# Low rows 320 words apart, and six buffers of marks in place of nine

**Trace summary.** The page is one execution under the profiler, slowest core; times in us unless marked ns, Lnnn a source line. Parts: engine busy times, 40 slices in busy tenths (PEclk is TensorE's granted clock), DMA queues, the critical chain, the costliest instruction groups (busy, mean ns, idle before and its releaser), DMA issues.

```text
span 555.6 us, 9447 instructions
## 1 busy us (share of the span) xinstructions
PE 542.0 (98%) x3406; PEld 492.8 (89%) x3406; DVE 356.1 (64%) x1438; ACT 360.7 (65%) x425; POOL 121.1 (22%) x135
## 2 busy tenths in 40 slices
PE   8999999999999999999999999999999999999991
PEld 7888888888888888888888999999999999999991
DVE  2898989867676776699788850056204565248666
ACT  3655657565656555677786784586656867667874
POOL 4740202020202010122397630031003021022111
PEclk9999999999999999999999999999999999999997
DMA  8979999989989887500014577768787776876681
GB/s 298 406 267 384 408 350 377 411 323 323 360 316 365 339 322 285 191 1 1 1 42 192 223 262 279 289 231 319 287 281 265 287 276 262 297 281 251 249 320 38
DMA packets 22719, 148.07 MB, mean 267 GB/s; under 512 B 2448, under 2 KB 2960, under 8 KB 6288
## 3 DMA queue, kind: packets, MB, share of 16 engines
q1 hardware_dynamic: 22384, 147.07, 70.3%
q10 hardware_dynamic: 288, 0.39, 0.3%
HBM read 143.26 MB, written 4.19 MB: 265 GB/s over the span
## 4 chain that ended last, share of the span: by engine, by line
PE 84%; DVE 9%; POOL 3%; issue 1%; DMA 1%; ACT 0%; POOLq 0%; SPq 0%; DVEq 0%
PE banks L492 36%; PE banks L517 17%; PE banks L519 16%; PE banks L538 5%; PE banks L474 5%; PE banks L539 5%; POOL feats L250 2%; DVE nodes L679 2%; DVE nodes L703 2%; DVE stats L672 1%; DMA wide<-in_x_cols_dram 1%; POOL mx_norm L236 1%; PE banks L575 1%; DVE moments L675 0%; POOL roots L236 0%
## 5 line engine op out<-in xcount | busy, mean ns | idle before, releaser
L492 PE MATMUL banks<-feats,ring 128*128 128x512 f32 x1024 | 241.5, 394 | 0.0
L492 PEld LDWEIGHTS banks<-feats,ring 128*128 128x128 f32 x1024 | 191.3, 188 | 38.7
L652 DVE TENSOR_SCALAR_CACHE_REDUCE marks<-raw 128x512 uint8<-128x512 f32 x256 | 160.5, 682 | 42.7 <-ACT ring L322 33.3
L517 PE MATMUL banks<-feats,ring 128*128 128x260 f32 x768 | 182.7, 284 | 0.4 <-DVE nodes L662 0.4
L519 PE MATMUL banks<-feats,ring 128*128 128x256 f32 x768 | 182.0, 279 | 0.0
L322 ACT ACTIVATE ring<-marks 128x2048 fp32r<-128x2048 uint8 x64 | 122.6, 1916 | 79.5 <-PE banks L492 79.5
L322 ACT ACTIVATE ring<-raw 128x2048 fp32r<-128x2048 f32 x64 | 121.4, 1909 | 59.9 <-PE banks L519 53.3
L519 PEld LDWEIGHTS banks<-feats,ring 128*128 128x128 f32 x768 | 145.8, 190 | 0.1
L517 PEld LDWEIGHTS banks<-feats,ring 128*128 128x128 f32 x768 | 144.2, 188 | 0.9 <-issue 0.8
L846 DVE SCALAR_TENSOR_TENSOR x1T_sb<-wide 128x256 f32<-128x256 f32 x32 | 13.5, 421 | 76.5 <-ACT wide L378 76.3
L538 PE MATMUL banks<-feats,ring 128*128 128x260 f32 x224 | 53.1, 283 | 0.0
(11 more groups left out here) (174 smaller groups left out, 455.8 us busy)
## 6 DMA issues: line engine op xcount, KB each, us to landing
raw<-in_adj_cols_dram SPq DMA_DIRECT2D x112, 1024.0 KB, 5.4
raw<-in_adj_tail_dram SPq DMA_DIRECT2D x16, 1024.0 KB, 5.1
wide<-in_x_dram SPq DMA_DIRECT2D x4, 1024.0 KB, 8.2
wide<-in_x_cols_dram SPq DMA_DIRECT2D x7, 512.0 KB, 12.5
out_dram<-nodes SPq DMA_DIRECT2D x7, 512.0 KB, 10.4
wide<-in_x_cols_dram SPq DMA_DIRECT2D x2, 256.0 KB, 4.6
out_dram<-nodes SPq DMA_DIRECT2D x1, 384.0 KB, 2.4
w_sb<-in_w_dram ACTq DMA_DIRECT2D x1, 256.0 KB, 3.6
```

The lines of the kernel that those rows point to most:

```text
L492: last = pe.matmul(acc[:, i, :].rearrange("p (s f) -> p s f", s=2), ring[:, n % RING, c, i * P:(i + 1) * P], both[:, :, C * q + c, :], sta ...
L517: pe.matmul(acc[:, i, 0:G], columns, low[:, t, 0:G], start=(t == 0), stop=False)
L652: last = dve.tensor_scalar(marks[:, n % BYTES, c, :], raw[:, n % RAW, c, :], 0.0, None, ALU.not_equal, ALU.add, accum_out=deg_parts[:, C * ...
```

**Timings so far.**

| what | before |
|---|---|
| time, median of 3 runs | 557.17 us (557.12 to 557.2) |
| the profiled execution's own time | 557.4 us |
| its span | 555.6 us |
| mean granted TensorE clock | 0.993 |
| PE busy | 542.0 us (98%) |
| DVE busy | 356.1 us (64%) |
| ACT busy | 360.7 us (65%) |
| POOL busy | 121.1 us (22%) |
| DMA | 148.07 MB, mean 267 GB/s |
| chain that ended last | PE 84%, DVE 9%, POOL 3% |

**Task.**

```python
# layer 0
A = (adj != 0)
hidden = x @ W0 + b
x = layernorm(x + A @ hidden / A.sum(axis=0)[:, None])
# layer 1 (artan = arctanh(clip), tan = tanh)
mx = x @ W1
XW = tan(|mx| / |x| * artan(|x|)) * mx / |mx|
gamma = maximum(2 / (1 - sum(XW * XW)), 1e-15)
two_mean = (adj @ (gamma * XW)) / clamp_abs(adj @ (gamma - 1))
a_mean = two_mean / (1 + sqrt(maximum(1 - sum(two_mean * two_mean), 1e-10)))
AXW = tan(adj.sum(axis=1) * artan(|a_mean|)) * a_mean / |a_mean|
out = layernorm(x + expmap0(relu(logmap0(AXW))))
```

**Change tried.** The low rows lie 320 words (1,280 bytes) apart instead of 272 words (1,088 bytes). `feats` grows by 32 x 48 x 4 = 6,144 bytes per partition, and the ring of marks shrinks from nine chunks of 2,048 bytes to six, by the same amount. No instruction is added or taken away.

```diff
-BYTES = 9
+BYTES = 6
-LW = F + 16
+LW = F + 64
```

**Forecast.** The prediction took PE (TensorE) to bound the kernel where the change acts. It summed 557.2 + 7.5 (late marks) + 1.5 (clock) - 2 (aligned rows) = 564.2 us, range 560 to 567.5 us.

**After the run.** New time over old: 1.0150, so slower.

| what | before | changed |
|---|---|---|
| time, median of 4 runs | 557.18 us (557.12 to 557.22) | 565.62 us (565.4 to 565.87) |
| ratio, 95% interval | 1 | 1.0150 (1.0139 to 1.0162) |
| the profiled execution's own time | 557.4 us | 565.87 us |
| its span | 555.6 us | 564.0 us |
| mean granted TensorE clock | 0.993 | 0.986 |

The changed kernel is 8.4 us slower. First its page: busy time by engine, the chain that ended last by engine, and the costliest group of TensorE.

What follows compares the result with a forecast made beforehand.

Steps and rivals of the forecast that it cites:

- The bound: Where the change acts: PE bounds the kernel, its chain of waits one unbroken PE piece through layer 0, PE 98% busy.
- The late marks, 7.5 us: Between the layers: with six buffers chunk 63's mark waits for chunk 57's conversion, so first normalised rows start 7.5 us later.
- Where TensorE first waits: End of layer 0: PE stands after the first tile of chunk 56, at about 237, needing the normalised rows.
- Nothing caught up: From the stand to 296.8: VectorE's work runs without a gap and PE is full, so the whole +7.5 us stays.
- The clock, 1.5 us: After PE's stand of 7.5 us: granted clock falls to half, and PE loses 1.5 us until it rises again.
- The aligned rows, -2 us: Matmuls reading low rows: alignment gains 0 to 2 ns from each of 2,048, 2 us in all.
- The sum: Whole kernel: 557.2 plus 7.5 for late marks, plus 1.5 for the clock, minus 2 for aligned rows, gives 564.2 us.
- The way to a faster kernel: All matmuls: alignment removes 10 to 12 ns each, about 32 us, time near 534 us; chance of faster 0.12.

**Why the prediction was right in its direction and its size.**

The main cause, outright: with six buffers of marks VectorE can write the last chunk of marks only after ScalarE has converted chunk 57, and it then begins the work between the layers 7.7 us late. TensorE waits for that work. Cutting the buffers from nine to six alone, with the rows left where they were, took 566.1 us against 557.3 before.

- **The bound.** That TensorE bounds the kernel and one unbroken piece of matmuls leads to the middle: so it was. Between the layers, though, the chain lay on VectorE and GpSimd before the change and lies on TensorE after it, which is why TensorE's share of the chain rose from 84% to 94% and why its slow matmuls count there.
- **The late marks, 7.5 us.** Worked out as one hand-over: conversion of chunk 57 done at 234.85, marks done at 237.3, the first normalised rows at 243.9. The trace has 237.5 and 244.08, and the first transposes were 7.7 us late. The prediction's own steps (237.3, then 4.7, 0.2, 1.65 and 0.2 us) add up to 244.05 and not to its 243.9, so the term should have read 7.7 us. With seven buffers, where the hand-over comes one chunk earlier, the stand fell from 6.4 to 2.8 us and a later 0.6 us (time 562.0 us); with eight it was all but gone (557.8 us). A cost even per buffer would have given 562.8 and 560.0 us: eight buffers rule that out, and seven alone would not have.
- **Where TensorE first waits.** The prediction had it wait after the first tile of chunk 56, for normalised rows. It waited 6.42 us ahead of that tile, since VectorE's sums that free the accumulator also stand behind the last marks in VectorE's order. This moved the wait and hardly its sum.
- **Nothing caught up.** Nearly so: TensorE was 9.1 us late at its first product with W1, 8.5 us at the start of layer 1, and the span ended 8.4 us late. Of the 0.6 us, 0.4 are a wait at the start of layer 1 that the kernel before had and the changed one has not.
- **The clock, 1.5 us.** The prediction took it from the end of the kernel before, where the clock fell 3.6 us after the last matmul. In the changed kernel it fell 4.5 us after the last matmul before the stand of 6.4 us, and 1.2 GHz lasted 4.9 us into the work that followed. With idle matmuls in the stand, which kept 2.4 GHz throughout, the kernel took 564.7 us (one of four executions 567.9) instead of 565.6, and the two spans differ by 1.1 us. The term was right in kind and 0.4 us too large. The moment at which the clock rises varies: with six buffers alone one execution ran at half clock for 6.3 us after its restart and took 566.8 us.
- **The aligned rows, -2 us.** This is the step that failed. The prediction took 0 to 2 ns per matmul from the last tile, where low and high rows are read alone (120.0 and 119.7 ns). There it did come, as 1.2 ns per low matmul over 32 of them, and nowhere else. Over 55 chunks of layer 0 the matmuls took 226.7 ns before and after, and layer 1 took 239.3 us both times; with the full clock kept, 272 and 320 words gave 564.85 and 564.7 us. The gain is nil within the noise. The 1 ns on each of 2,048 matmuls that made the 2 us was not worked out from those rows, which differed by 0.3 ns.
- **The sum.** Foretold 7.5 + 1.5 - 2 = 7.0 us, measured 7.3 + 1.1 + 0 = 8.4 us. Two terms were 0.2 and 0.4 us too large, and the alignment did not give its 2 us, so the total came out 1.4 us too low and not 2 us: that much of its nearness is luck.
- **The way to a faster kernel.** It supposed that aligned rows would remove the time that each matmul takes beyond one column per 0.417 ns, and put that at 10 to 12 ns. It is 11.7 ns for the low matmuls of the last tile, 13.0 ns for the high ones, whose rows were aligned before the change too, and 13.4 ns at 512 columns. So the kernel before already spoke against this way, and with every row on a multiple of 256 bytes the 13.4 ns are still there.

**What to carry to other kernels.**

The depth of a ring of buffers need not show in the steady state. Look for the place where the producing engine has to finish early to take up its next job, count how many chunks ahead it must be there, and price each buffer by that hand-over: here nine and eight buffers were nearly equal, the next one cost 4 us and the one after it 4 us more. A stand of TensorE can cost more than its length: here the slow matmuls behind it added 1.1 us. Ask, too, which engine the chain will run over once the wait is there. Before trading buffers for alignment, compare the pace of the matmuls that read aligned and unaligned rows in the trace at hand.

**What the runs showed of the hardware.**

- Rows of fp32r that start on multiples of 4 bytes (261 words apart) are read more slowly: 232.4 ns for a matmul of 512 columns, half of them from such rows, against 226.7 ns with the rows 272 words (64-byte multiples) or 320 words (256-byte multiples) apart. The kernel took 572.7 us against 564.85 us with 272 words. The Trainium skill ("SBUF — State Buffer", "Operand start alignment") lets an operand of 4-byte elements start at any multiple of its element size and calls that a matter of legality, not speed; this run shows a price for it in speed. Row starts on multiples of 8, 16 or 32 bytes were not tried.
- With seven buffers of marks the granted clock fell from 2.4 to 1.2 GHz only after TensorE had worked again: it had stood for 2.8 us, and the fall came 0.8 us into the matmuls that followed and lasted 3.4 us. With 6.4 us of stand the fall came 4.5 us after the last matmul in one execution and 2.5 us in another; the clock was then at half for 4.9 us of the work behind the stand in the first and for 6.3 us in the other.
- The time of a 512-column fp32r matmul, 226.7 ns, is 13.4 ns over 512 columns at 2.4 GHz (213.3 ns). The Trainium skill ("TensorE: Matmul & The Clock Gate", "Wait — 56ns, not 53.3ns?") puts the fixed cost at about 2.5 ns per matmul; the measured 13.4 ns decides here, and neither the alignment of the rows nor the clock, which was granted in full, accounts for it. What does was not tried.
